# References of the normalization groups taken one image at a time from the pixels in SBUF, and one more half stored by groups

### What is the reference?

```python
def _L0_conv_ref(x, w1, b1, wk, bk, b_adap, w_fuse, b_fuse):
    K = 3
    PAD = (K - 1) // 2
    N, C, H, W = x.shape
    Cm = w1.shape[0]                                    # 32
    f = relu(_conv1x1(x, w1, b1))
    pooled = x.reshape(N, C, K, H // K, K, W // K).max(axis=(3, 5))
    g = relu(_conv1x1(pooled, w1, b1))
    W_dyn = wk[None, None, :, None, None] * g[:, :, None, :, :] + bk[None, None, :, None, None]
    y = conv_general_dilated(f.reshape(1, N * Cm, H, W), W_dyn.reshape(N * Cm, Cm, K, K), ...,
                             feature_group_count=N).reshape(N, Cm, H, W) + b_adap[None, :, None, None]
    return _conv1x1(y, w_fuse, b_fuse)

def _gn(v, G=32, eps=1e-5):
    g = v.reshape(B_, G, C_ // G, H_, W_)
    m = mean(g, axis=(2, 3, 4)); s = var(g, axis=(2, 3, 4))
    return ((g - m) / sqrt(s + eps)).reshape(v.shape)

x = x + _L0_conv_ref(_gn(x), w1, b1, wk, bk, b_adap, w_fuse, b_fuse)
```

### What does the change do?

The gather of the first pixels goes, with its tile. From image 3 on, each image's reference is made in the odd step two images ahead: one product from the first pixel in SBUF, placed ahead of the product of the statistics, and one copy by VectorE ahead of the reduction of the statistics. ScalarE waits for that copy before it squares the image. The references live in five columns, and the product's result in one column of PSUM. Half 61 is now stored in three groups, as halves 62 and 63 were.

```diff
@@ -40,7 +40,7 @@
 
 
 GROUPS = 3
-GROUPED = 2
+GROUPED = 3
 GPIX = CPIX // GROUPS
 
 
@@ -54,9 +54,6 @@
 AHEAD = 3
 EARLY = 4
 DEEP = 12
-
-
-REFS = 4
 
 BOX = TAPS
 KILL = -(2.0 ** 126)
@@ -105,8 +102,7 @@
         stats = sb("stats", [P, 3, 8])
         strip_max = sb("strip_max", [P, STRIPS, 3])
         pooled = sb("pooled", [P, 2, TAPS + 2])
-        ref = sb("ref", [P, N])
-        pixels = sb("pixels", [P, N])
+        ref = sb("ref", [P, NX])
         fbias = sb("fbias", [P, 1])
         warm = sb("warm", [P, 1])
         sm = sb("sm", [P, 6])
@@ -117,7 +113,7 @@
         gate_ps = c_ps[:, 3, 400:400 + TAPS + 1]
         first_gate_ps = ab_ps[:, 3, 400:400 + TAPS + 1]
         stat_ps = c_ps[:, 3, 416:424]
-        ref_ps = c_ps[:, 3, 440:440 + N]
+        ref_ps = c_ps[:, 3, 440:441]
         zb_ps = c_ps[:, 3, 432:433]
         tapw_ps = c_ps[:, 0, 384:384 + P]
 
@@ -131,7 +127,6 @@
         stw_ready = sem("stw_ready")
         zb_summed = sem("zb_summed")
         zb_ready = sem("zb_ready")
-        pixels_loaded = sem("pixels_loaded")
         x_first = [sem(f"x_first{i}") for i in range(STRIPS)]
         x_loaded = [sem(f"x_loaded{i}") for i in range(SLOTS)]
         x_loaded_low = [sem(f"x_loaded_low{i}") for i in range(SLOTS)]
@@ -245,10 +240,6 @@
                 to = dram(out_d, h).rearrange("p (q w) -> p q w", q=CHUNKS)[:, :, g * GPIX:(g + 1) * GPIX]
                 sp.dma_start(to, group(h, g)).then_inc(x_stored[h % SLOTS], 16)
 
-            def load_pixels():
-                with nc.allow_non_contiguous_dma(reason="the first pixel of each image"):
-                    sp.dma_start(pixels[:], x_d.rearrange("n p w -> p n w")[:, :, 0]).then_inc(pixels_loaded, 16)
-
             for h in range(HALVES):
                 for j in range(3):
                     sp.dma_start(strip(h, j), dram(x_d, h)[:, j * SPIX:(j + 1) * SPIX]
@@ -265,9 +256,7 @@
 
             for h in range(STEPS - GROUPED):
                 store(h)
-                if h == 0:
-                    load_pixels()
-                elif h < DEEP:
+                if 0 < h < DEEP:
                     load(h - 1 + SLOTS)
                 elif DEEP < h < STEPS - SLOTS - 2:
                     load(h - 2 + SLOTS)
@@ -336,7 +325,7 @@
                 pool.wait_ge(mean_ready, m + 1)
                 mean, square_mean = (pooled[:, m % 2, TAPS + i:TAPS + i + 1] for i in range(2))
                 (shift, minus_var, v, r0, r1, r2) = (sm[:, i:i + 1] for i in range(CHAIN))
-                then(nc.gpsimd.tensor_tensor(shift, mean, ref[:, m:m + 1], ALU.subtract), m, 1)
+                then(nc.gpsimd.tensor_tensor(shift, mean, ref[:, m % NX:m % NX + 1], ALU.subtract), m, 1)
                 then(nc.gpsimd.tensor_scalar(minus_var, shift, shift, square_mean, ALU.mult, ALU.subtract), m, 2)
                 then(nc.gpsimd.tensor_scalar(v, minus_var, -1.0, EPS, ALU.mult, ALU.add), m, 3)
                 then(nc.gpsimd.tensor_tensor(r0, v, minus_half, ALU.pow), m, 4)
@@ -378,11 +367,11 @@
                 m, p = h // HALVES, SQUARES * (h % HALVES) + j
                 here(act, h, HROWS // SQUARES * j, HROWS // SQUARES * (j + 1))
                 if p == 0:
-                    act.wait_ge(ref_ready, min(m, REFS) + 1)
+                    act.wait_ge(ref_ready, m + 1)
                     wait(act, stat_summed, m - 1)
                 wait(act, squared, HALVES * SQUARES * m + p)
                 nc.scalar.activation(squares[:], half(h)[:, j * QPIX:(j + 1) * QPIX], ACT.Square,
-                                     bias=ref[:, m:m + 1], scale=-1.0,
+                                     bias=ref[:, m % NX:m % NX + 1], scale=-1.0,
                                      accum_out=stats_of(m)[:, 4 + p:5 + p]).then_inc(squared, 1)
 
 
@@ -480,8 +469,7 @@
 
             def take_ref(m):
                 dve.wait_ge(ref_summed, m + 1)
-                end = N if m == REFS else m + 1
-                nc.vector.tensor_copy(ref[:, m:end], ref_ps[:, m:end]).then_inc(ref_ready, 1)
+                nc.vector.tensor_copy(ref[:, m % NX:m % NX + 1], ref_ps).then_inc(ref_ready, 1)
 
             def take_stats(m):
                 dve.wait_ge(stat_summed, m + 1)
@@ -542,6 +530,8 @@
                     pool_maxima(1)
                     continue
                 product(t - 1, 0)
+                if k == 1 and 2 < n + 2 < N:
+                    take_ref(n + 2)
                 if k == 1 and 1 < n + 1 < N:
                     take_stats(n + 1)
                 add(t - 1, 0)
@@ -554,8 +544,6 @@
                 product(t - 1, 2)
                 if k == 1 and 1 < n + 1 < N:
                     take_gates(n + 1)
-                if k == 0 and n + 2 <= REFS:
-                    take_ref(n + 2)
                 if k == 0 and n < N:
                     take_tapw(n)
                 add(t - 1, 2)
@@ -626,13 +614,9 @@
                 last.then_inc(c_summed, 1)
 
             def sum_ref(m):
-                if m == REFS:
-                    pe.wait_ge(pixels_loaded, 16)
-                    nc.tensor.matmul(ref_ps, avg4, pixels[:], start=True, stop=True).then_inc(ref_summed, 1)
-                else:
-                    here(pe, HALVES * m, 0, 1)
-                    nc.tensor.matmul(ref_ps[:, m:m + 1], avg4, x_sb[:, m % NX, 0:1], start=True, stop=True
-                                     ).then_inc(ref_summed, 1)
+                here(pe, HALVES * m, 0, 1)
+                nc.tensor.matmul(ref_ps, avg4, x_sb[:, m % NX, 0:1], start=True, stop=True
+                                 ).then_inc(ref_summed, 1)
 
             def sum_stats(m):
                 pe.wait_ge(squared, HALVES * SQUARES * (m + 1))
@@ -681,8 +665,10 @@
                     wait(pe, c_added, GROUPS * (t - 1))
                 if k == 0 and n < N:
                     pe.wait_ge(tapsel_ready, n + 1)
-                if k == 1 and n + 2 <= REFS:
-                    pe.wait_ge(ref_ready, n + 3)
+                if t == 1:
+                    pe.wait_ge(ref_ready, 3)
+                if k == 1 and 2 < n + 2 < N:
+                    sum_ref(n + 2)
                 if k == 1 and 1 < n + 1 < N:
                     sum_stats(n + 1)
                 if c:
@@ -691,6 +677,8 @@
                     project(t)
 
                 wait(pe, c_added, GROUPS * (t - 1) + (1 if ab else 0))
+                if k == 1 and 2 < n + 2 < N:
+                    pe.wait_ge(ref_ready, n + 3)
                 if k == 1 and 1 < n + 1 < N:
                     pe.wait_ge(mean_ready, n + 2)
                 if t == 1:
@@ -705,8 +693,8 @@
                     pe.wait_ge(mean_ready, 2)
                 if k == 1 and 1 < n + 1 < N:
                     sum_gates(n + 1)
-                if k == 0 and n + 2 <= REFS:
-                    sum_ref(n + 2)
+                if t == 0:
+                    sum_ref(2)
                 if k == 0 and n < N:
                     sum_tapw(n)
                 if c:
```

### Where does the old version spend its time?

How to read it: one execution, slowest core, us unless ns; L and a number is a source line. 1 busy time by engine, 2 the same in 40 slices (tenths; PEclk the granted TensorE clock), 3 DMA queues, 4 the chain that set the end, 5 groups by cost and what they waited for, 6 DMA issues and landing times.

```text
span 731.2 us, 14304 instructions
## 1 busy us (share of the span) xinstructions
PE 629.5 (86%) x5740; PEld 259.7 (36%) x5740; DVE 684.2 (94%) x555; ACT 573.7 (78%) x702; POOL 574.7 (79%) x421
## 2 busy tenths in 40 slices
PE   1898999899999989999898888888888888888993
PEld 0333433333333333333333333333333333333331
DVE  6798999999999999999999999999999999999964
ACT  5776988888889888888987878877778778789730
POOL 6889788988888898888878877779777788798600
PEclk9999999999999999999999999999999999999998
DMA  9999999999999999999999999999999999999968
GB/s 355 421 424 354 389 425 427 431 425 431 426 429 431 431 426 428 432 429 428 426 433 428 429 428 432 429 428 430 431 429 427 431 429 432 416 425 355 427 265 327
DMA packets 28467, 303.53 MB, mean 415 GB/s; under 512 B 6705, under 2 KB 10097, under 8 KB 10993
## 3 DMA queue, kind: packets, MB, share of 16 engines
q1 hardware_dynamic: 28256, 302.48, 98.4%
q10 hardware_dynamic: 144, 0.13, 0.1%
HBM read 151.60 MB, written 150.99 MB: 414 GB/s over the span
## 4 chain that ended last, share of the span: by engine, by line
DVE 48%; DMA 26%; issue 11%; POOL 7%; PE 5%; SPq 1%; ACT 1%; DVEq 0%; POOLq 0%; ACTq 0%
DVE x_sb L511 25%; DVE strip_max L472 20%; DMA x_out<-x_sb 13%; DMA x_sb<-x_in 11%; POOL sums L317 5%; PE c_ps L623 2%; DMA tapsel<-tapsel_in 1%; POOL x_sb L297 1%; PE ab_ps L600 1%; PE ab_ps L611 1%; DVE tapw L504 1%; DVE tapsel L499 1%; PE ab_ps L583 1%; PE ab_ps L591 0%; DVE fbias L494 0%
## 5 line engine op out<-in xcount | busy, mean ns | idle before, releaser
L511 DVE SCALAR_TENSOR_TENSOR x_sb<-c_ps,zbias,x_sb 128x1536 f32<-128x1536 f32 x190 | 342.1, 1801 | 8.4 <-PE c_ps L623 8.4
L472 DVE TENSOR_REDUCE strip_max<-x_sb 128x3 f32<-128x1536 f32 x192 | 332.5, 1735 | 0.2 <-DMA x_sb<-x_in 0.2
L317 POOL TENSOR_TENSOR sums<-sums,x_sb 128x1152 f32<-128x1152 f32 x120 | 317.5, 2646 | 13.2 <-POOL sums L317 0.4
L384 ACT ACTIVATE squares<-x_sb,ref 128x2304 bf16<-128x2304 f32 x128 | 282.5, 2207 | 23.1 <-DMA x_sb<-x_in 21.2
L623 PE MATMUL c_ps<-fields,tapw 32*128 32x384 f32 x1520 | 181.8, 532 | 16.5 <-DVE x_sb L511 15.0
L317 POOL TENSOR_TENSOR sums<-x_sb 128x1152 f32<-128x1152 f32 x60 | 159.8, 2664 | 43.9 <-DMA x_sb<-x_in 43.9
L583 PE MATMUL ab_ps<-x_sb,w_fold 128*32 128x480 f32 (+2 forms) x1536 | 157.6, 536 | 17.2 <-ACT fields L420 15.5
L408 ACT ACTIVATE f_sb<-ab_ps,fbias 128x480 f32<-128x480 f32 (+1 forms) x192 | 118.0, 633 | 60.3 <-PE ab_ps L583 55.8
L600 PE MATMUL ab_ps<-f_sb,stw 128*32 128x392 f32 x1152 | 140.8, 501 | 4.5 <-ACT f_sb L408 4.5
L611 PE MATMUL ab_ps<-s_sb,const_sb 32*128 32x384 f32 x1152 | 136.6, 485 | 6.0 <-ACT s_sb L415 5.9
L623 PEld LDWEIGHTS c_ps<-fields,tapw 32*128 32x128 f32 x1520 | 64.8, 183 | 84.6 <-DVE x_sb L511 81.6
(11 more groups left out here) (54 smaller groups left out, 223.1 us busy)
## 6 DMA issues: line engine op xcount, KB each, us to landing
x_out<-x_sb SPq DMA_DIRECT2D x62, 2304.0 KB, 25.6
x_sb<-x_in SPq DMA_DIRECT2D x50, 2304.0 KB, 27.9
x_sb<-x_in SPq DMA_DIRECT2D x24, 1152.0 KB, 21.9
x_sb<-x_in SPq DMA_DIRECT2D x6, 768.0 KB, 8.6
x_out<-x_sb SPq DMA_DIRECT2D x6, 768.0 KB, 6.7
const_sb<-const_in SPq DMA_DIRECT2D x1, 352.5 KB, 10.6
const_sb<-const_in ACTq DMA_DIRECT2D x1, 128.0 KB, 5.2
w_sb<-w_in SPq DMA_DIRECT2D x1, 64.0 KB, 10.7
```

The lines of the kernel that those rows point to most:

```text
L317: nc.gpsimd.tensor_tensor(to, quarter(h, 0) if j == 1 else to, quarter(h, j), ALU.add).then_inc(summed, 1)
L384: nc.scalar.activation(squares[:], half(h)[:, j * QPIX:(j + 1) * QPIX], ACT.Square, bias=ref[:, m:m + 1], scale=-1.0, accum_out=stats_of(m ...
L472: nc.vector.tensor_reduce(strip_max[:, p, :], blocks, AX.XY, ALU.max).then_inc(maxed, 1)
L511: nc.vector.scalar_tensor_tensor(part, c_banks(h, g)[:, :, 0:GPIX], zbias[:], part, ALU.add, ALU.add).then_inc(c_added, 1)
```

### What were the times without the change?

| what | value |
|---|---|
| time, median of 3 runs | 732.85 us (732.75 to 732.93) |
| time of the profiled execution | 733.01 us |
| its span | 731.2 us |
| VectorE (DVE) busy | 684.2 us, 94% |
| TensorE (PE) busy | 629.5 us, 86% |
| GpSimd (POOL) busy | 574.7 us, 79% |
| ScalarE (ACT) busy | 573.7 us, 78% |
| DMA, mean over the span | 415 GB/s, 303.53 MB in 28,467 packets, 6,705 of them under 512 B |
| whole-half stores, issue to landing | 25.6 us (median of 62) |
| whole-half loads, issue to landing | 27.9 us (median of 50) |
| gather of the pixels, issue to landing | 21.0 us, issued at 48.84 us |

### What was expected?

DMA was taken to bound most of the kernel (22.0 us an image), with VectorE close behind (21.1). The sum was 732.85 - 4.5 + 1.2 + 0.2 - 1.0 = 728.75, predicted as 728.8 us, range 726.6 to 731.0.

### Faster or slower?

Run time went down by 0.6%.

The kernel after takes 728.52 us (median of 4 runs, 728.42 to 728.61) against 732.80 us (the three runs of the kernel before and one more); the ratio is 0.994 with a 95% interval of 0.9928 to 0.9952. That is 4.3 us less. The profiled execution took 728.5 us, its span is 726.7 us. Of the 11 executions in the last experiment one was slow, with 1,237.59 us, and its ratio leaves that one out.

A forecast was written before the change was run, and what follows sets the result against it.

The forecast's parts named there:

- the first term of the forecast: Between 60 and 80 us: removing the gather of 4,096 single pixels frees DMA time, 4.5 us off the end.
- VectorE stays under DMA's pace: Per image: 28 more copies cost VectorE 0.2 us at most, making 21.3 us, still below DMA's 22.0.
- ScalarE's wait for the copy: At ScalarE's first square of the odd half: it waits some 1 us for the copy; slack behind it takes that.
- The later start of odd halves, 1.2 us plus 0.2 for the copies: Where DMA leads: the product needs half t + 3, shifting odd halves once, 1.2 us, and 0.2 for the last copies.
- The stores by groups, 1.0 us off the tail: Tail, 704 to 710 us: half 61 stored by groups fills the DMA hole; about 1 us off the end.
- The strongest rival, 735 us from a VectorE without slack: Wait and copy cost each of 28 images about 0.25 us, 7 us in all, ending near 735; chance of slower 0.05.

The follow-up runs named there:

- the last experiment: The kernel before with half 61 too stored by groups, gather kept, nothing else changed: 733.52 us against 733.12 us, ratio 1.0006.

### Why was the prediction right, and where two of its terms were not?

The time was forecast as 728.8 us and measured as 728.52, against 732.80 before. The main cause is the first term of the forecast: the gather of single pixels cost DMA time while the DMA queues were full, and that time came off the end. With the gather alone taken out of the kernel before, the time is 728.47 us, so all other parts of the change together are worth nothing that the runs can tell from zero.

**The gather, 4.5 us: right, in mechanism and in size.** The step was that the bandwidth which the stretch from 60 to 80 us lacks is the gather's price. After the change the stretch moves 429 GB/s where it moved 339, and at 623 us a load arrives 4.73 us earlier than before. With the gather alone taken out of the kernel before, the time fell by 4.66 us (728.47 against 733.13); with the gather alone put back into the kernel after, read by nobody, the gain was gone (733.06 against 733.12). The gather's 4,096 elements make a packet each: with it, those 20 us saw 4,155 packets under 512 B and 6.81 MB, without it 58 and 8.57 MB. The packets did not run over the whole stretch: from 65.5 to 69.0 us they occupied the engines all but alone (DMA share 0.97, 35 GB/s), which is 3.1 us lost, and another 1.7 us are lost in the 15 us behind them (381 GB/s against 431). The Trainium skill says of this in "DMA: Bandwidth & Descriptors", Rules for kernel authors, that a strided or non-contiguous last dimension is lowered to one descriptor per element; the packet counts agree.

**VectorE stays under DMA's pace: right.** The step was that 28 copies add 0.2 us at most to 21.1 us an image, under DMA's 22.0. There are 27 more. An image became 21.18 us, and VectorE's busy time over the kernel did not change (684.2 and 684.9 us). The copy's record is 0.16 us, but the next instruction starts 0.08 us behind its start. ScalarE's wait for the copy was expected to go into its slack. It is there, 26.6 us in all over the kernel, and it does not show in the time, as the kernel without gather and without a copy per image takes 728.47 us.

**The later start of odd halves, 1.2 us plus 0.2 for the copies: the delay is there, the cost is not.** The step was that the product's wait for the half, and the copies, shift the adds and with them the end. The adds follow the loads 1.78 us later than they did (loads 4.73 us earlier, the last add 2.95), once and not per image, as the step said. But 1.12 us of this are not the wait itself: behind it TensorE's granted clock fell to 0.55, and one add came that much later. In another execution of the same code up to the tail, with half 61 stored whole, TensorE waited 0.19 us and not 1.38 there, the clock stayed at 1.00, and the last add came 1.23 us earlier, in 728.71 us.

With the reference made from the first pixel of the image before, which is in SBUF already, the last add came 1.54 us earlier and the kernel took 729.03 us, no less. What failed is the step from the adds to the end: a shift of the adds was charged in full, though the end waits for the last stores to leave the DMA engines. In that run the bulk of the stores was through 1.65 us earlier, and then one DMA engine alone went on for over 2 us at about 25 GB/s.

**The stores by groups, 1.0 us off the tail: this step failed.** It said that a DMA hole of 3 us, when filled, shortens the queue at the end. The hole was filled: the DMA share near 704 us rose from 0.51 to 0.98. But put into the kernel before alone, the groups gave 733.52 us against 733.12, and taken back from the kernel after they cost nothing (ratio 0.9939 against 0.9940). Where the store of half 61 is done earlier, gaps open later between the groups of halves 62 and 63, which wait for their adds (share 0.92, 330 GB/s from 711 to 728 us, where 1.00 and 377 stood); and the groups, in packets of 1.5 KB, move at 377 GB/s with a share of 1.00, where whole halves, in packets of up to 18 KB, move 429. What was left of the gain, about half a microsecond in the bulk of the stores, went to a trickle of 17 to 27 GB/s at the end, again one DMA engine alone.

So the sum came out close in part by luck: 1.4 us that were charged and 1.0 us that were credited did not show in the time, and they all but cancel. The first term alone gives 732.80 - 4.5 = 728.3. The strongest rival, 735 us from a VectorE without slack that pays for the wait and the copy in each image, did not come: VectorE's cost per image was 0.05 us, not 0.25.

What stays open: why one DMA engine ends over 2 us behind the others in some variants of the tail (each seen in one profiled execution), why the transfers right behind the gather are slower, and why the gather costs 3.2 us behind the store of half 20 and 4.5 at its old place. There it holds back more DMA work at first (about 7.4 us), of which it wins back some 3.4 between 640 and 680 us, where the kernel after has gaps and this one has none; this was read from windows only.

### What carries over to other kernels?

Where the DMA queues are full, price a transfer by the bandwidth that the stretch lacks while it runs, not by its bytes: 16 KB in single elements cost 4.5 us here, as much as 1.9 MB in whole rows. A share of DMA near 1.00 says that the engines are occupied, not that they move much (0.97 stood beside 35 GB/s); read the GB/s beside it. A shift of the compute engines, and a hole filled in the DMA queue, count for the end only after asking what the last stores wait for; try each alone, since two such terms can cancel and make a sum look right.

### What was not expected of the hardware?

After a wait of TensorE for a load, its granted clock fell; it had been busy for 0.64 us of the 2 us ahead of the end of the wait. Windows of the kernel after, ahead of and behind the wait that ends at 623.01 us:

```profile
621.00:623.00 2.00, 0.64 (x10) 0.12 (x3) 2.00 (x2) 1.90 (x5) 0.06 (x1) 1.00 1.03 442
624.40:628.20 3.80, 3.80 (x25) 0.95 (x21) 3.62 (x4) 2.31 (x2) 3.23 (x8) 0.55 1.01 429
```

A clock of 0.55 is all but the lower level, 1.2 GHz. The 18 matmuls of one stage took 3.87 us there, and VectorE waited 1.04 us for TensorE. In the execution of the kernel with half 61 stored whole, TensorE had been busy for 1.81 us of the same 2 us, waited 0.19 us, kept a clock of 1.00, and the stage took 2.18 us. With the reference that waits for no load the clock stayed at 1.00 from 400 to 640 us. The loss did not reach the end of this kernel, where DMA sets the pace.

Placed behind the store of half 20, one gather of 16 KB held the issue of the next transfer for 17.52 us, long enough for the DMA queues to run partly dry (share 0.68) in spite of ten halves of buffer.
